# Joint move-and-sum stage of a two-layer graph kernel: ScalarE's one-hots ahead of its row copies, register loads at their use, three of five lane one-hots on VectorE in the last phase

## The edit

Three edits, all in `over_turns` and `move_and_sum`:

1. On ACT alone, in the looped turns, the sums' one-hots 2k and 2k + 1 come ahead of the row copies of move k (`sums_first`).
2. `load` at the head of a turn is gone. On DVE and PE each move loads its one register itself, and on DVE each sum loads its one register between L904 and the addition of `keep`. A joint turn so has 14 loads of one register on DVE in place of one of 5 and one of 15, and on PE 5 of one register in place of one of 5.
3. In phase 5 DVE makes three of the five lane one-hots and ACT two; in the other phases it stays two and three.

```diff
-def over_turns(eng, move, add, settle=None, load=None):
+def over_turns(eng, move, add, settle=None, sums_first=False):
...
         def turn(i, apart):
-            loaded = load(c, i) if load else None
             for k in range(MOVES):
-                if c < KC:
-                    move(i + c * TURNS, k, loaded)
+                if c < KC and (apart or not sums_first):
+                    move(i + c * TURNS, k)
                 if c and not apart:
                     for t in range(2 * k, min(2 * k + 2, SUMS)):
-                        add(i + (c - 1) * TURNS, t, loaded)
+                        add(i + (c - 1) * TURNS, t, 3 if c == KC else 2)
+                if c < KC and not apart and sums_first:
+                    move(i + c * TURNS, k)
                 if c < KC and settle:
                     settle(i + c * TURNS, k)
...
-            q_regs = [dve.alloc_register(f"sum_dve{i}") for i in range(SUMS + LAG)]
-
-            def load(c, i):
-                windows, wins = None, None
-                if c < KC:
-                    windows = load_windows(dve, step_tab, win_regs, (i + c * TURNS) * MOVES)
-                if c:
-                    dve.load(q_regs, q_tab[0:1, bass.ds((i + (c - 1) * TURNS) * SUMS, SUMS + LAG)])
-                    wins = [dve.snap(r).with_bounds(min_val=0, max_val=NW - 1) for r in q_regs]
-                return windows, wins
+            q_regs = [dve.alloc_register(f"sum_dve{i}") for i in range(SUMS)]
+
+            def window_of(q, t):
+                dve.load(q_regs[t:t + 1], q_tab[0:1, bass.ds(q, 1)])
+                return dve.snap(q_regs[t]).with_bounds(min_val=0, max_val=NW - 1)
 
-            def move(turn, k, loaded):
-                windows = loaded[0][k]
+            def move(turn, k):
                 g = turn * MOVES + k
+                windows = load_windows(dve, step_tab, win_regs[k:k + 1], g)[0]
                 dve.wait_ge(rows_in[k], turn * 32 + 32)
...
-                dve.tensor_tensor(hot[:, s, 0:VT, :], lane_row[:, :].unsqueeze(1).to_broadcast([P, VT, P]),
-                                  split3(back[:, t, :], G)[:, 0:VT, D:D + 1].to_broadcast([P, VT, P]), ALU.is_equal)
+                dve.tensor_tensor(hot[:, s, 0:on_dve, :], lane_row[:, :].unsqueeze(1).to_broadcast([P, on_dve, P]),
+                                  split3(back[:, t, :], G)[:, 0:on_dve, D:D + 1].to_broadcast([P, on_dve, P]), ALU.is_equal)
...
-                    keep(q - LAG, (t - LAG) % SUMS, loaded[1][t])
+                    keep(q - LAG, (t - LAG) % SUMS, window_of(q, t))
...
-            over_turns(dve, move, add, settle, load)
-            dve.load(q_regs[0:LAG], q_tab[0:1, bass.ds(NQ, LAG)])
+            over_turns(dve, move, add, settle)
...
-            def move(turn, k, loaded):
-                windows = loaded[k]
+            def move(turn, k):
+                windows = load_windows(pe, step_tab, pe_regs[k:k + 1], turn * MOVES + k)[0]
...
-                for j in range(VT, G):
+                for j in range(on_dve, G):
...
-            over_turns(act, move, add)
+            over_turns(act, move, add, sums_first=True)
```

More of the change, by code:

```diff
@@ L768, in move_and_sum @@
                  step_tab, q_tab, tables, tile_base, moved, acc, passed):
-    VT = 2
     RB = 3
@@ L793, in move_and_sum @@
         dst_rows = split3(part_of_spare(2 * MOVES * GE).bitcast(I32), MOVES)
-        away = part_of_spare(SB * (G - VT) * P).rearrange("p (a b c) -> p a b c", a=SB, b=G - VT)
+        away = part_of_spare(SB * 3 * P).rearrange("p (a b c) -> p a b c", a=SB, b=3)
         base_rows = sb("base_rows", [3, MOVES, G * NW], BF16)
@@ L824, in _ @@
         def _(sp):
-            def move(turn, k, _):
+            def move(turn, k):
                 g = turn * MOVES + k
@@ L830, in move, with add @@
                 sp.dma_start(base_rows[:, k, :], tile_base[:, bass.ds(g * (G * NW), G * NW)]).then_inc(rows_in[k], 16)
-            def add(turn, t, _):
+            def add(turn, t, on_dve):
                 q = turn * SUMS + t
@@ L894, in keep, with add @@
                 dve.tensor_tensor(here, here, sum_at(t), ALU.add).then_inc(added, 1)
-            def add(turn, t, loaded):
+            def add(turn, t, on_dve):
                 q = turn * SUMS + t
@@ L901, in add @@
                 wait(dve, summed, q - (SB - 1))
-                dve.tensor_tensor(hot[:, s, 0:VT, :], lane_row[:, :].unsqueeze(1).to_broadcast([P, VT, P]),
-                                  split3(back[:, t, :], G)[:, 0:VT, D:D + 1].to_broadcast([P, VT, P]), ALU.is_equal)
+                dve.tensor_tensor(hot[:, s, 0:on_dve, :], lane_row[:, :].unsqueeze(1).to_broadcast([P, on_dve, P]),
+                                  split3(back[:, t, :], G)[:, 0:on_dve, D:D + 1].to_broadcast([P, on_dve, P]), ALU.is_equal)
                 dve.tensor_tensor(split3(left[:, s, :], G), split3(back[:, t, :], G)[:, :, 0:D], high_rows(t), ALU.subtract).then_inc(left_made, 1)
                 if not (isinstance(q, int) and q < LAG):
-                    keep(q - LAG, (t - LAG) % SUMS, loaded[1][t])
+                    keep(q - LAG, (t - LAG) % SUMS, window_of(q, t))
                 dve.wait_ge(left_made, q + 1)
                 dve.tensor_tensor(rest[:, s, :], left[:, s, :], high_halves(left[:, s, :]), ALU.subtract).then_inc(lane_made, 1)
-            over_turns(dve, move, add, settle, load)
-            dve.load(q_regs[0:LAG], q_tab[0:1, bass.ds(NQ, LAG)])
+            over_turns(dve, move, add, settle)
             dve.wait_ge(summed, NQ)
             for i in range(LAG):
-                keep(NQ - LAG + i, (i - LAG) % SUMS, dve.snap(q_regs[i]).with_bounds(min_val=0, max_val=NW - 1))
+                keep(NQ - LAG + i, (i - LAG) % SUMS, window_of(NQ + i, i))
         @block.tensor
@@ L918, in _, with move @@
             pe.sem_inc(extra_done, 1)
-            def load(c, i):
-                return load_windows(pe, step_tab, pe_regs, (i + c * TURNS) * MOVES) if c < KC else None
-            def move(turn, k, loaded):
-                windows = loaded[k]
+            def move(turn, k):
+                windows = load_windows(pe, step_tab, pe_regs[k:k + 1], turn * MOVES + k)[0]
                 g, h = turn * MOVES + k, k % RB
@@ L962, in add, with move @@
                 last.then_inc(summed, 1)
-            over_turns(pe, move, add, load=load)
+            over_turns(pe, move, add)
         @block.scalar
         def _(act):
-            def move(turn, k, _):
+            def move(turn, k):
                 g = turn * MOVES + k
@@ L980, in add @@
                 wait(act, near_made, q - (SB - 1))
-                for j in range(VT, G):
-                    last = act.activation(away[:, s, j - VT, :], lane_row[:, :], ACT.Abs,
+                for j in range(on_dve, G):
+                    last = act.activation(away[:, s, j - on_dve, :], lane_row[:, :], ACT.Abs,
                                           bias=back[:, t, j * ROW + D:j * ROW + D + 1], scale=-1.0)
@@ L987, in add @@
                 wait(act, summed, q - (SB - 1))
-                act.activation(hot[:, s, VT:, :], away[:, s, :, :], ACT.Relu, bias=ones[:, 0:1], scale=-1.0).then_inc(near_made, 1)
-            over_turns(act, move, add)
+                act.activation(hot[:, s, on_dve:, :], away[:, s, 0:G - on_dve, :], ACT.Relu, bias=ones[:, 0:1], scale=-1.0).then_inc(near_made, 1)
+            over_turns(act, move, add, sums_first=True)
         @block.gpsimd
```

## The program it belongs to

```python
deg   = segment_sum(w, src); dinv = deg ** -0.5
agg   = segment_sum((dinv[src] * w * dinv[dst])[:, None] * x[dst], src)
x     = layernorm(x + agg @ W.T + b)
```

## Baseline

| what | value |
|---|---|
| runs, median (lowest to highest) | 10469.5 us (10469.41 to 10473.64) |
| the profiled execution: its time, its span | 10466.71 us, 10464.9 us |
| mean granted TensorE clock | 0.563 of full speed |
| phase 0 (moves alone) | 1285 to 2096 us of the span |
| phases 1 to 4 (joint) | 2096 to 5702 us |
| phase 5 (sums alone) | 5702 to 6079 us |
| busy share of the span: PE, DVE, ACT, POOL | 70%, 57%, 38%, 60% |

### One profiled run, no edit

The page is one execution under the profiler, slowest core; times in us unless marked ns, Lnnn a source line. Parts: engine busy times, 40 slices in busy tenths (PEclk is TensorE's granted clock), DMA queues, the critical chain, the costliest instruction groups (busy, mean ns, idle before and its releaser), DMA issues. The chain is left out here.

```text
span 10464.9 us, 252582 instructions
## 1 busy us (share of the span) xinstructions
PE 7337.2 (70%) x65650; PEld 6063.6 (58%) x65651; DVE 5917.6 (57%) x20529; ACT 3955.1 (38%) x13004; POOL 6244.1 (60%) x6304
## 2 busy tenths in 40 slices
PE   5999433355555555555555659999999999999996
PEld 4888411133333333333333548888888888888885
DVE  5888633366666666666666774444444444444444
ACT  4888321155555555555555941111111111111111
POOL 0000077777666666666665017777777777777773
PEclk9999755555555555555555555555555555555556
DMA  5940132254444444444443343333333333333332
GB/s 229 378 169 0 33 81 77 73 123 112 111 111 112 109 109 111 111 110 108 108 109 98 102 113 87 86 86 87 86 87 86 86 86 87 86 86 86 86 86 57
DMA packets 706637, 1085.09 MB, mean 104 GB/s; under 512 B 212289, under 2 KB 448148, under 8 KB 706295
## 3 DMA queue, kind: packets, MB, share of 16 engines
q1 hardware_dynamic: 506548, 774.81, 27.1%
q0 software_dynamic: 200000, 309.20, 11.1%
HBM read 757.38 MB, written 325.98 MB: 104 GB/s over the span
## 5 line engine op out<-in xcount | busy, mean ns | idle before, releaser
L999 POOL DMA_INDIRECT moved<-tables,place x3125 | 3116.7, 997 | 2432.0 <-issue 2009.8
L1367 POOL DMA_INDIRECT tables<-a_half,src_i x3125 | 3078.7, 985 | 1491.3 <-issue 951.7
L961 PE MATMUL ps_moved<-tables,lane_hot 128*128 128x64 bf16 x11250 | 1024.8, 239 | 1382.9 <-ACT lane_hot L988 972.9
L961 PEld LDWEIGHTS ps_moved<-tables,lane_hot 128*128 128x128 bf16 x11250 | 867.1, 126 | 1697.5 <-issue 1406.4
L1468 ACT ACTIVATE src_cols<-src_cols 128x640 f32<-128x640 f32 x625 | 460.5, 737 | 3513.7 <-DVE src_cols L1392 3513.7
L973 ACT ACTIVATE tables<-ps_rows,edge_cols 128x64 f32<-128x64 f32 x3125 | 709.7, 319 | 2405.5 <-PE ps_rows L944 1790.0
L1392 DVE TENSOR_TENSOR src_cols<-ps_pre,tables 128x640 f32<-128x640 f32 x625 | 515.2, 824 | 1823.5 <-DMA tables<-a_half,src_i 1823.5
L932 PE MATMUL ps_rows<-tables,dst_hot 128*128 x10830 | 742.1, 241 | 1099.7 <-DVE dst_hot L861 1088.7
L1487 PE MATMUL ps_msum<-tables,src_cols 128*128 128x64 f32 x6250 | 1498.2, 426 | 0.0
L1487 PEld LDWEIGHTS ps_msum<-tables,src_cols 128*128 128x128 f32 x6250 | 1380.7, 329 | 136.8 <-issue 136.8
L932 PEld LDWEIGHTS ps_rows<-tables,dst_hot 128*128 128x128 bf16 x10830 | 644.5, 128 | 1201.8 <-issue 1183.9
(11 more groups left out here) (224 smaller groups left out, 9665.5 us busy)
## 6 DMA issues: line engine op xcount, KB each, us to landing
tables<-in_dst SPq DMA_DIRECT2D x625, 320.0 KB
tables<-moved SPq DMA_DIRECT2D x1125, 162.5 KB
moved<-sums SPq DMA_DIRECT2D x281, 650.0 KB, 5.9
m_dst_rows<-in_dst SPq DMA_DIRECT2D x625, 160.0 KB
moved<-tables,place POOLq DMA_INDIRECT x3125
tables<-a_half,src_i POOLq DMA_INDIRECT x3125
b_rows<-b_half SPq DMA_DIRECT2D x625, 48.0 KB
base_rows<-tile_bases SPq DMA_DIRECT2D x625, 2.9 KB
```

The costliest lines, as they stand in the source:

```text
L961: last = pe.matmul(sum_at(t), hot[:, s, j, :], piece, start=(i == j == 0), stop=(i == 2 and j == G - 1))
L999: pool.indirect_dma_start(out=moved[:, :], out_offset=bass.IndirectOffsetOnAxis(ap=place[:, k, j:j + 1], axis=0), in_=rows[:, k, j, :], in ...
L1367: pool.indirect_dma_start(out=a_rows[:, s, j, :], out_offset=None, in_=a_dram[:, :], in_offset=bass.IndirectOffsetOnAxis(ap=src_i[:, s, j: ...
```

## Timing with the edit

Change in run time: -3.6%.

| | changed kernel | kernel before, same chip |
|---|---|---|
| median of 4 runs (lowest to highest) | 10093.67 us (10089.04 to 10101.89) | 10471.57 us (10469.41 to 10474.65) |
| ratio, 95% interval | 0.964 (0.9623 to 0.9656) | |
| profiled execution: time, span | 10096.58 us, 10094.7 us | 10466.71 us, 10464.9 us |
| phase 0 | 808.9 us | 811.2 us |
| joint phases 1 to 4, sum | 821.9, 821.4, 818.9, 821.4: 3283.6 us | 878.6, 904.1, 909.8, 913.5: 3605.9 us |

A forecast was written before the change was run, and what follows sets the result against it. Joint turns, lengthened by the ACT-PE-DVE ring and DVE's head stops, were to fall to POOL's scatter pace: -350 there and -47 in phase 5 from 10466.7 us gave 10069.7, forecast as 10072 us, range 10025 to 10170.

The forecast's parts named there:

- The bound: Joint phases: a turn falls from 36.1 us to POOL's pace, 25 scatters of 1.30 us, 32.6 us.
- The joint term, -350: Joint phases 1 to 4: 350 us saved, taken near the first of two bounds, 345 and 381 us.
- the near end: Joint phases: 3261 us left if only POOL's 345 us of waiting goes; the other bound was 3225 us.
- The order and the loads: ACT's reordering shortens its ring with PE and DVE; single loads cut DVE's 5.46 us turn head to 1.1 us.
- The loads: DVE and PE: one register load about 0.30 us; 0.45 us with its address ahead of four moves; nothing in DVE's sums.
- Phase 5, -47: Phase 5: the load leaves DVE's head, a sum takes 1.41 us; 41 to 53 us gained, 47 taken.
- The ring rival: Joint turn: ACT's order does not shorten the ring; turn 34.5 us, gain 156 us, 10267 us in all; chance 0.12.
- The rival in which loads stop DVE: DVE at L894 and L861: each load stops it; joint turn 40.3 us, 11000 us in all; chance 0.04.
- POOL slows down: POOL's scatters: 5 ns longer at a DMA share of 0.50, 12 us in all; moves the forecast within its range only.

The follow-up runs named there:

- e10_four_scatters: Changed kernel without the scatter of every fifth tile, so its sums lack those rows: ratio 0.9089, joint phases 2860 us, phase 0 651.3 us.
- e5_two_loads: Changed kernel with each sum's load issued twice; the repeats fell away at build, leaving the changed kernel again: ratio 0.9642, joint phases 3275.2 us.
- e1_order: Kernel before with ACT's new order alone (one-hots ahead of row copies): ratio 0.969, joint phases 3274.8 us, phase 5 376.8 us.
- e2_loads: Changed kernel without ACT's new order and the three one-hots, so the single loads alone: ratio 0.9761, joint phases 3385.3 us, phase 5 351.3 us.
- e9_six_registers: Changed kernel with each sum loading six registers in one instruction and using the first: ratio 0.9786, joint phases 3329.6 us, phase 5 438.7 us.
- e4_no_three: Changed kernel with the split two and three also in phase 5: ratio 0.9662, joint phases 3280.2 us, phase 5 351.3 us.
- e8_dst_twice: Changed kernel with DVE's dst one-hot made a second time into a buffer nothing reads: ratio 0.9752, joint phases 3360 us, phase 0 827.3 us.
- e12_dst_tensor: Changed kernel with the dst one-hot made by tensor-with-tensor instead of tensor-with-scalar comparison: ratio 0.9698, joint phases 3323.8 us, phase 0 829.3 us.

## Looking back

### Why the prediction was right, and which term was mis-sized

- **The bound.** That a joint turn falls to POOL's pace, with no wait of POOL's left, was right: a turn is 25 x (1.009 + 0.305) = 32.8 us, as measured, and `e10_four_scatters` shows that it moves with POOL's scatters.
- **The joint term, -350, was -322.** The step that failed is the one that set POOL's pace: "The longer scatters of today are partly those after a long wait (1.33 us in rows 3), partly the reads beside them", with 3261 us as the near end. The scatters went to 1.009 us, beyond the 1.000 of before, so 3283.6 us lies outside the bounds by 23 (14 in `e5_two_loads`, the same program once more). The wait is not what made the 1.33 us of the earlier trace rows. It is the same coincidence: that scatter ended at 3017.42, 0.84 us after the end of L871, which follows L861 in the timeline of DVE of the kernel before:

```profile
3015.91 0.67 DVE L871 TENSOR_TENSOR place_hot<-lane_row,src_cols 128x490 bf16<-128x490 bf16 x1
```

  In the kernel before, 97 joint scatters follow more than 1 us of idle time: 78 of them take 1.09 us or more, and each ends 0.83 or 0.84 us after an L871 or L861; the other 19, after such a wait too, take 0.95 or 0.96 us. These 97 are 29 us of the excess of 101. They went with the waits, but without the waits other scatters met DVE's work: 629 took over 1.0 us instead of 486, and the excess rose to 122 us (113 in `e5_two_loads`). The stops of DVE do not decide it: `e1_order` keeps them and has 113.
- **The order and the loads.** The prediction gave the gain to both together and did not say that either could be spared. In the joint phases the order alone does it. In `e2_loads`, with a short head and the single loads in the rounds, POOL still lost 111 us.
- **The loads.** One register takes 0.305 us (0.30 estimated). By the 600 ns that the prediction quoted from the Trainium skill, DMA: Bandwidth & Descriptors, section "Latency and other measured facts", it would be twice as long; the trace disagrees. In front of L856, 347.4 us of idle time stand against the 1.1 + 4 x (0.45 + 0.13) = 3.4 us a turn of the prediction, 340 us. In the sums they cost nothing (L889: 0.1 us), and the reason given, that work already issued covers them, passed the test of `e9_six_registers`.
- **Phase 5, -47, was -48.** L897 with 384 elements took 549 ns (0.555 estimated), and ACT was the next bound with the old split, as `e4_no_three` shows.
- **The rivals.** The ring rival's price for a turn, 34.5 us, is near the 33.9 us of `e2_loads`, in which the ring does stay, but its gain of 156 us in the joint phases was 221 there. The rival in which loads stop DVE fell with L889. "POOL slows down" was right in kind, at 21 us and not 12 (12 in `e5_two_loads`, so the size is not clear of the spread), and for another reason than the one given.

### What to carry to other kernels

Where two engines wait for each other around a ring, look first for a wait that stands in an in-order list ahead of work that doesn't need it: swapping the two cost nothing and gave the whole joint gain here. Parts of a change that remove the same loss don't add up, and a part that is a loss by itself (three one-hots, +30 us) can be a gain once another has moved the bound (-22 us). Beside an engine at its limit, price the neighbours' work not only by its own time but by what it does to the durations of the bound engine.

### What the runs showed of the hardware

- A scatter that POOL issues takes 0.96 us, and up to 1.47 us in the changed kernel (1.73 in `e8_dst_twice`) where it starts within certain DVE instructions: it ends 0.82 to 0.87 us after theirs. Those seen in this part have both inputs in SBUF (L866, L897, L899, L903, and L856 in `e12_dst_tensor`) or are the int32 comparison with a scalar (L856, L862). The reductions of L874 and the additions of L889, each with one input in PSUM, do not hold it: 39 scatters that start with over 0.17 us of an L874 left take at most 0.963 us, and 12 that start so within an L889 of `e9_six_registers` at most 0.961 us. The Trainium skill, SBUF — State Buffer, section "Who interferes with whom", says that DVE and GpSimd share a pair of SBUF ports under an exclusive lock, that a DVE instruction with two SBUF inputs contends with a GpSimd instruction that reads SBUF, and that `tensor_scalar` can contend as well, in a mode with two ports. The trace agrees for the instructions with two SBUF inputs and for the reductions and additions; in which mode L856 ran, no run shows.
- It goes the other way too: in the changed kernel the comparison L856 or L862 takes 0.553 us as a rule, but 0.63 us in the mean, and up to 0.79, for the 169 that start 0.4 to 0.7 us into a scatter.
- The cost depends on how the two lists fall against each other: `e9_six_registers` added no vector instruction, only later starts, and its excess rose from 122 to 168 us.
